# A four-layer gated MoE kernel: the second set of output rows is zeroed later in layer 2, and layer 3's expert weights are loaded one behind each pair's stored rows

**Trace summary.** One profiled execution on the slowest core, in us unless ns is written; L12 is line 12 of the kernel. 1 busy time (PEld: TensorE's weight loads), 2 busy tenths in 40 slices (PEclk: granted clock), 3 DMA queues, 4 the chain that ended last, 5 costly groups with the idle time before them and its releaser, 6 DMA issues.

```text
span 1834.4 us, 31737 instructions
## 1 busy us (share of the span) xinstructions
PE 1698.5 (93%) x11266; PEld 1543.1 (84%) x11266; DVE 856.7 (47%) x1858; ACT 479.1 (26%) x1536; POOL 653.9 (36%) x650
## 2 busy tenths in 40 slices
PE   7999999999899998599996799999999999998994
PEld 5898999999677777499996688898999998898993
DVE  4343222222587886545553543443333334574443
ACT  2421111111455554011110221322223222322321
POOL 3101333333376665134453211003333332305662
PEclk9999999999998999599998898999999999899997
DMA  8052222222710000222233600242222227203446
GB/s 314 24 221 62 36 39 38 35 39 39 285 30 25 29 29 27 78 41 47 47 53 90 267 12 18 93 161 58 36 36 41 36 33 272 88 27 67 70 72 164
DMA packets 74085, 145.62 MB, mean 79 GB/s; under 512 B 9659, under 2 KB 62191, under 8 KB 69071
## 3 DMA queue, kind: packets, MB, share of 16 engines
q0 software_dynamic: 32144, 45.93, 14.5%
q1 hardware_dynamic: 41791, 97.67, 14.1%
HBM read 101.76 MB, written 41.81 MB: 78 GB/s over the span
## 4 chain that ended last, share of the span: by engine, by line
PE 85%; DVE 7%; DMA 3%; issue 2%; ACT 2%; POOL 1%; SPq 0%; DVEq 0%; POOLq 0%; ACTq 0%
PE ps L612 34%; PE ps L626 29%; PE ps L765 3%; PE ps L736 3%; PE ps L1037 2%; PE ps L1028 2%; PE ps L751 2%; PE ps L579 1%; PE ps L594 1%; DVE W L1411 1%; PE ps L801 1%; DVE xn L1380 1%; PE ps L930 1%; PE ps L933 1%; PE ps L726 1%
## 5 line engine op out<-in xcount | busy, mean ns | idle before, releaser
L626 PE MATMUL ps<-W,misc 128*128 (+1 forms) x2200 | 505.0, 381 | 5.2 <-ACT misc L1101 3.5
L626 PEld LDWEIGHTS ps<-W,misc 128*128 128x128 f32 x2200 | 406.8, 191 | 56.2 <-ACT misc L1101 5.1
L549 POOL DMA_INDIRECT y_rows<-tiles,idx x127 | 208.5, 1642 | 471.3 <-DVE tiles L1769 464.2
L612 PEld LDWEIGHTS ps<-xT,X 128*128 128x128 f32 x2496 | 292.1, 193 | 11.8 <-issue 8.0
L1101 ACT ACTIVATE misc<-ps,b1T 128x128 f32<-128x128 f32 x660 | 182.5, 379 | 453.9 <-PE ps L612 453.9
L612 PE MATMUL ps<-xT,X 128*128 128x128 f32 x2496 | 293.1, 276 | 6.8 <-issue 6.8
L535 POOL DMA_INDIRECT tiles<-xn_rows,idx x137 | 139.3, 1017 | 273.2 <-DVEq L1736 194.8
L612 PEld LDWEIGHTS ps<-xT,W 128*128 128x128 f32 x1872 | 223.9, 194 | 8.3 <-issue 4.5
L612 PE MATMUL ps<-xT,W 128*128 128x128 f32 x1872 | 224.8, 277 | 3.4 <-issue 3.3
L1746 DVE COPY X<-W 128x2048 f32 x78 | 103.3, 1324 | 227.8 <-PE ps L612 227.8
L612 PE MATMUL ps<-arena,W 128*128 128x128 f32 x1280 | 157.3, 282 | 1.4 <-issue 1.4
(11 more groups left out here) (277 smaller groups left out, 1967.3 us busy)
## 6 DMA issues: line engine op xcount, KB each, us to landing
W<-in_w SPq DMA_DIRECT2D x18, 2048.0 KB, 17.4
W<-in_w SPq DMA_DIRECT2D x8, 1536.0 KB, 18.9
W<-in_w SPq DMA_DIRECT2D x9, 1024.0 KB, 17.7
y_rows<-X SPq DMA_DIRECT2D x64, 128.0 KB, 1.9
X<-y_rows SPq DMA_DIRECT2D x16, 512.0 KB, 7.1
xn_rows<-W SPq DMA_DIRECT2D x24, 256.0 KB, 2.1
tiles<-xn_rows,idx POOLq DMA_INDIRECT x137, 2.8
y_rows<-zb POOLq DMA_DIRECT2D x1, 2176.0 KB, 11.2
```

What stands on the lines that cost most here:

```text
L549: pool.indirect_dma_start(y_rows[0:ROWS_ALL, :], bass.IndirectOffsetOnAxis(ap=idx[:, j:j + 1].bitcast(U32), axis=0), ysl[u], None, compute ...
L612: m = pe.matmul(ps[2 * u + c // 4][:, c % 4 * P:(c % 4 + 1) * P], w1[l][j % 2][:, at:at + P] if is_slot(l, i) else W[:, E * WSIZE[l] + at: ...
L626: m = pe.matmul(ps[4 + 2 * bank_set(l, i)][:, 0:D], hT[l][:, i % 2, c * P:(c + 1) * P], W[:, bass.ds(e * WSIZE[l] + (DK * UP[l] + c * D), D)],
```

**Starting point.**

- time, median of 3 runs: 1843.27 us (1835.62 to 1845.15)
- profiled execution: its own time, span: 1836.31 us, 1834.4 us
- busy: PE, PEld: 1698.5 us (93%), 1543.1 us (84%)
- busy: DVE, POOL, ACT: 856.7, 653.9, 479.1 us
- mean granted TensorE clock: 0.955 of full speed
- moved by DMA: 145.62 MB, mean 79 GB/s

**Reference program.**

```python
x = x + tanh(g_xattn[0]) * L0_xattn(layernorm(x), ctx, ctx, ...)
x = x + tanh(g_ffn[0])   * L0_ffn(layernorm(x), ...)      # hidden 1024
x = x + tanh(g_xattn[1]) * L1_xattn(layernorm(x), ctx, ctx, side, mask, ...)
x = x + tanh(g_ffn[1])   * L1_ffn(layernorm(x), ...)      # hidden 512, gated
x = x + tanh(g_xattn[2]) * L2_xattn(layernorm(x), ctx, ...)
x = x + tanh(g_ffn[2])   * L2_ffn(layernorm(x), ...)      # hidden 1024
x = x + tanh(g_xattn[3]) * L3_xattn(layernorm(x), ctx, ...)
x = x + tanh(g_ffn[3])   * L3_ffn(layernorm(x), ...)      # hidden 512

def L3_ffn(h):                       # the layer whose weights the change moves
    w, idx = top_k(softmax(h @ router_w + router_b), 2)
    shared = gelu(h @ sw1 + sb1) @ sw2 + sb2
    eo = gelu(h @ rw1[e] + rb1[e]) @ rw2[e] + rb2[e]      # for every expert e
    return shared + sum over the two chosen experts of w * eo
```

**Patch.** In layer 3, SP issues no expert's weights ahead of the stores; it issues the weights of expert p behind the store of pair p, and the broadcast biases behind all eight pairs. In layer 2, POOL issues the DMA of the zeros not before the loop over the pairs but inside it, at step s = 3. Bytes, arithmetic and the number of transfers stay as they were.

```diff
@@ sync engine
                 if SHARED[l]:
                     weights(l, E)
-                early = [4, 7, 4, 8][l]
+                early = [4, 7, 4, 0][l]
                 for e in range(early):
                     weights(l, e)
                 if l == 3:
-                    sp.dma_start(b2b[3], a["b2_3"][0:E * D].partition_broadcast(P)).then_inc(b2_in, 16)
 
                     sp.wait_ge(y_ready, E0[3])
                     sp.dma_start(b2s, a["b2_3"][E * D:(E + 1) * D].partition_broadcast(P)).then_inc(b1_in, 16)
                     sp.dma_start(b1T[:, 0:(E + 1) * HID[l] // P], a["b1_3"]).then_inc(b1_in, 16)
...
                 if SHARED[l]:
                     for p in range(NP):
                         sp.wait_ge(xr_ready, C0[l] + p + 1)
                         sp.dma_start(xn_rows[2 * p * P:2 * (p + 1) * P, :].rearrange("(t p) d -> p t d", p=P),
                                      xra[l][:, p % 2, :, :]).then_inc(xn_stored[p % 2], 16)
+                        if l == 3:
+
+                            weights(3, p)
...
+                if l == 3:
+                    sp.dma_start(b2b[3], a["b2_3"][0:E * D].partition_broadcast(P)).then_inc(b2_in, 16)
@@ gpsimd
                 if l == 2:
-                    pool.dma_start(y_rows[ROWS_ODD:ROWS_ODD + ROWS_ALL, :].rearrange("(p i) (h n) -> p (i h) n", p=P, h=2),
-                                   zb[:, :].bitcast(F32).unsqueeze(1).to_broadcast([P, 2 * (NT + 1), P])).then_inc(odd_zero, 16)
-
                     rstd_a(2, 0, 0, 2)
                     rstd_a(2, 1, 2, 2)
                     for s in range(NP + 5):
                         if s + 2 < NP:
                             rstd_a(2, s + 2, 2 * (s + 2), 2)
+                        if s == 3:
+
+                            pool.dma_start(y_rows[ROWS_ODD:ROWS_ODD + ROWS_ALL, :].rearrange("(p i) (h n) -> p (i h) n", p=P, h=2),
+                                           zb[:, :].bitcast(F32).unsqueeze(1).to_broadcast([P, 2 * (NT + 1), P])).then_inc(odd_zero, 16)
                         if s >= 5:
                             rstd_g(2, s - 5, 2 * (s - 5), 2)
```

**Forecast.** The prediction took a transfer queued behind others, not TensorE, to bound the kernel at both places. It summed 5 (start of layer 2) + 5 (layer 3) + 1.5 (clock) = 11.5 us off 1843.27, so 1832 us, range 1824 to 1841.

**Outcome.** The kernel now needs 0.62% less time.

| | before | after |
|---|---|---|
| time, median (12 runs each) | 1842.67 us (1835.62 to 1848.07) | 1830.73 us (1820.16 to 1837.96) |
| ratio | | 0.9938, 95% interval 0.9915 to 0.9961 |
| span of the profiled execution | 1834.4 us | 1831.9 us |
| mean granted TensorE clock | 0.955 | 0.954 |
| busy: PE, DVE, POOL, ACT | 1698.5, 856.7, 653.9, 479.1 us | 1702.5, 862.6, 653.5, 478.9 us |

The account below looks back on a forecast made before the run.

Parts of the forecast that it names:

- 5 us saved: Start of layer 2: with the zeros out of the way, X's first quarter lands 4 to 5 us after issue, saving 5 us.
- bound 6.1: Start of layer 2: most that could be saved, from first statistics at 1010.10 back to setup's end at 1004.04, 6.1 us.
- a transfer queued behind others: Start of layer 2 and layer 3's first store: what binds the kernel at both places, rather than TensorE.
- about 5.0 us earlier: Layer 3: third pair's normalization, waiting 6.16 us for the first store, would start about 5.0 us earlier without the queue.
- 1 to 2 us may come back: Layer 3 after the stall: 16 matmuls slowed by the lower clock level, 3.41 us against 1.79, may regain 1 to 2 us.
- The way to the other side: Layers 2 and 3: weights delay seven later stores about 3 us each, zeros hold up a store; 1853 us; slower 0.05.
- share the DMA engines: Layer 2, step 3: zeros run beside weights wanted only several steps later; their 1.87 us of issue fall into waits.

**Why the prediction was right.**

It forecast 1832 us (1824 to 1841), 11.5 us less than 1843.27; the kernel after took 1830.73 us, 11.9 less than the 1842.67 of before, ratio 0.9938 (0.9915 to 0.9961, which is 7.2 to 15.7 us). Both waits that it named were there and went away; its terms were not all of the right size.

**The main cause.** Two waits for a DMA stood on the path only because larger transfers, wanted by nobody yet, had been issued ahead. At the start of layer 2 the first read of X was issued 2.1 us behind 2.2 MB of zeros in GpSimd's queue: 10.04 us from its issue to VectorE's first statistics, 4.12 without them, 5.9 us less. In layer 3 the first store of a pair stood behind 9 MB of weights and 1 MB of biases and landed 13.36 us after its issue; layer 3 went from 283.8 to 278.1 us, 5.6 less. Together that is 11.5 us, well inside the measured 7.2 to 15.7. With the zeros moved alone, the first statistics came after 3.90 us and layer 3 stayed at 284.0 us; with the weights moved alone, layer 3 took 278.1 us and the start of layer 2 stayed at 10.19 us.

**Start of layer 2, "5 us saved", bound 6.1.** It saved 5.9 us. The prediction took X's first quarter to land 4 to 5 us after its issue and counted with the far end. It landed after 4.10, 0.12 us behind VectorE's setup, the last row of which ends at 1015.73 us; with the zeros moved alone the chain goes through that setup instead and the statistics come after 3.90. So the gain ran up to the bound that the prediction had named. With half of the zeros left ahead, the first statistics came after 5.76 us: the delay grows with the bytes, but not in proportion.

The prediction called this a transfer queued behind others, but the zeros and X are in two queues. The Trainium skill says in "DMA: Bandwidth & Descriptors", section "Queues, rings and completion order", that each DMA engine takes packets in turn from the queues that have work. The traces agree where both queues had packets: from 1005 to 1007 us of the kernel before, GpSimd's queue (q0) and SP's (q1) moved as many (packets, MB, share of 16 engines):

```profile
q0 software_dynamic: 123, 0.50, 83.8%
q1 hardware_dynamic: 124, 0.13, 17.9%
```

The zeros go in packets of 4 KB and X in packets of 1 KB, so equal turns give the zeros most of the bytes. With the zeros issued beside the first weights of layer 2 instead, the two queues moved 329 and 334 packets from 1022 to 1037 us, of 4 and mostly 16 KB, and the zeros took 26.6 us to land in place of 9.9. But turns explain only the end of X's delay. From 1000 to 1004 us of the kernel before, the zeros' queue alone moved anything:

```profile
q0 software_dynamic: 297, 1.22, 88.8%
```

No packet of X ran before 1004.9 us, 4.9 after its issue; without the zeros the first came 1.0 us after it. That is most of the 5.9 us, and what kept X's packets from starting isn't shown.

**Layer 3, "about 5.0 us earlier".** The third pair's normalization, which had sat 6.16 us waiting for the store, started right behind its own input. The eight stores' issues span 42.8 us instead of 49.6, which is 6.9 less before rounding: the 5.0 us of the wait (1565.16 less the 1560.1 at which its input was there), and the rest goes with TensorE's clock, below. With only the biases moved behind the stores the wait fell to 4.41 us and layer 3 to 281.5.

**The clock, "1 to 2 us may come back", 1.5 in the sum.** Some 1.8 us came back, and 1.1 were lost again further on. Over the stretch of the eight stores the granted clock rose from 0.83 to 0.96 (the lower of the two levels, 1.2 GHz, was granted for less of it), and 16 matmuls that had taken 3.41 us took 1.80. But about 50 us after the eighth store, where the first slots begin (a slot is 128 rows gathered for one expert), the clock now fell too. The busy times of that stretch (the columns are the stretch, its length, busy us with counts of PE, PEld, DVE, ACT and POOL, the granted clock, the DMA share and GB/s), before:

```profile
1651.30:1661.30 10.00, 6.65 (x41) 5.38 (x39) 3.00 (x9) 2.29 (x8) 4.99 (x5) 1.00 0.31 92
```

and after:

```profile
1648.45:1658.45 10.00, 6.96 (x38) 6.11 (x38) 3.05 (x8) 2.05 (x8) 4.99 (x5) 0.83 0.30 92
```

Both are the sixth stretch of 10 us from the eighth store on, with a thin stretch of TensorE in them; the clock stayed at 1.00 before and fell to 0.83 after. From the eighth store to the final read it took 1813.38 - 1601.3 = 212.1 us before and 1811.61 - 1598.45 = 213.2 after. So of the 6.9 us, 1.1 were lost in the tail and 0.15 ahead of the first store, which leaves the layer's 5.6. With the weights moved alone, and with them all behind the last store, the clock was 0.83 there as well, and the tail of the layer 213.3 and 213.4 us; in the two runs that left the experts' weights ahead the tail was 212.3 and 211.8. Why the clock falls in that stretch only when the weights are behind the stores isn't shown. The clock's net was thus some 0.7 us and not 1.5, and the start of layer 2 gave 5.9 and not 5: that the sum of the two stages is the forecast 11.5 to the tenth is partly luck.

**The way to the other side, "weights among the stores delay each by 3 us", 1853 us.** The time wasn't lost, though the early stores were delayed. The stores were issued 3.9 to 7.1 us apart, each with a 1 MB load behind it that landed 4.9 to 8.7 us after its own issue. A store took up to 5.1 us to land, where with all loads behind the last store none took over 2.9; but each pair's buffer is wanted again only two pairs later, and no normalization waited for a store. The eight stores spanned 42.8 us with the loads between and 42.7 without. The zeros met nothing that was waited for: not even the weights with which the prediction had them share the DMA engines, as the last of layer 2's first five weight loads had landed 2.8 us before the zeros' issue at 1051.21 us.

**What stays open.** Between the first statistics and the end of layer 2 the three kernels with layer 3's weights behind its stores took 517.6 to 517.8 us, and the three with them ahead 519.5 to 521.1, though those weights are issued only after this stretch. TensorE was busy there for 498.4 to 498.6 us in the first three and 500.5 to 501.6 in the others, with as many matmuls, so the difference goes with how fast they ran. Whether the change makes it isn't settled by one trace of each; it would add 1.9 us to the 11.5. The comparisons of total time of the single parts (0.9988, 0.9949 to 1.0028, for the zeros; 0.996, 0.9923 to 0.9996, for the weights) are too coarse to tell 6 us from 3; the split rests on the traces. The median of the kernel before was itself 1847.29 us beside the single parts and 1842.67 beside the whole change.

**What to carry to other kernels.**

For every transfer on the path, look at what was issued ahead of it, on its own queue and on the others, and when that is first needed: issue the large and patient ones behind the small and urgent ones. Then ask what else must end before the same point, here VectorE's setup: that bounds the gain, and once the transfer is as quick as that, almost nothing is won by making it faster still. And when one change is worth 0.6% and the runs of one kernel spread by 0.7 to 1.5%, cut the traces at marks that all versions share and compare stage by stage.

**What the runs showed that was not expected.**

Layer 1, with the same code in all six kernels, took from 543.9 to 562.7 us. Most of its 16 tiles run in one of two rhythms. The busy times of the same 100 us of the kernel before, and of the kernel with the zeros at step 0, both in the quicker one (a store of rows every 15.4 us):

```profile
606.00:706.00 100.00, 93.21 (x610) 75.53 (x609) 81.43 (x147) 55.25 (x237) 68.18 (x80) 0.98 0.09 28
```

```profile
606.00:706.00 100.00, 93.30 (x617) 75.21 (x616) 82.41 (x149) 55.78 (x237) 66.54 (x76) 1.00 0.10 29
```

and of the kernel after, in the slower one (every 17.1 us):

```profile
606.00:706.00 100.00, 92.59 (x554) 75.21 (x554) 76.76 (x134) 49.67 (x211) 62.24 (x72) 0.90 0.09 26
```

In the slower rhythm the granted clock is 0.90, and TensorE is busy for as long with fewer matmuls (554 against 610). Seven tiles of the kernel after ran in the slower rhythm; at 1.7 us each that is 12 us, the 12.1 us by which its layer 1 was longer and as much as the whole effect of the change. Whether the lower clock makes the slower rhythm or follows from it was not tried. The kernel with the zeros moved alone changed from 15.4 to 17.1 us after about the sixth tile within one execution and kept to it for the next five.

SP's issue of four reads of X took 6.97 and 6.84 us in the two kernels with all the zeros ahead, 3.26 with half of them, and 2.03 in the three others: the issuing itself slowed with the amount of zeros in flight, and what SP issues next came later too, the first weights of layer 2 at 9.2 us after the read of X instead of 3.4.
